# Mirrored blocks of a symmetrised matrix by DMA transposes

## The diff under test

The mirrored blocks are no longer transposed by TensorE and copied by ScalarE: the SP queue issues two DMA transposes per shell, SBUF to SBUF, one for each half, and the products wait for these. The PSUM tile `ft` goes, and the tile `tp` of the adjacency transposes has four banks instead of two. The hi halves move from GpSimd to ScalarE. The normalisation moves from VectorE to ScalarE, as one activation with scale and bias; GpSimd computes the bias (`shift2`) in two more operations per shell, and takes the negated copy of `g` from ScalarE. Shell 0 is finished ahead of the loop, its products come right after the transposes of shell 1, and 50 filler matmuls before step 2 go.

```diff
-    ROWS, COLS, XLN, DIAG = 4, 2, 4, 3
+    ROWS, COLS, XLN, DIAG, TP, MIRRORS = 4, 2, 4, 3, 4, 4
...
-        norm2 = sb("norm2", [P, 2, F], F32)
+        norm2 = sb("norm2", [P, 2, 2, F], F32)
...
-        tp = psum("tp", [P, 2, CW], F32)
-        ft = psum("ft", [P, 2, BPC, 2, P], F16)
+        tp = psum("tp", [P, TP, CW], F32)
...
-        PRODUCTS = [0, 0, 4, 4, 4, 4, 4, 3, 4, 3, 4, 3, 4, 3, 4, 3, 4, 5, 4]
-        steps, products_done = [], 0
+        PRODUCTS = [0, 0, 0, 4, 4, 4, 4, 4, 4, 4, 4, 4, 4, 4, 4, 4, 4, 4, 0]
+        steps, products_done = [], NCH
         for s in range(len(PRODUCTS)):
-            step = [("C", s - 2, 0)] if 0 <= s - 2 < NB - 1 else []
-            for i in range(NCH):
-                if s < NB and i < len(blocks_of(s)):
-                    step.append(("T", s, i))
-                if 0 <= s - 2 < NB - 1 and i < len(blocks_of(s - 1)):
-                    step.append(("M", s - 2, i))
+            step = [("C", s - 2, 0)] if 1 <= s - 2 < NB - 1 else []
+            turns = len(blocks_of(s)) if s < NB else 0
             due = [("P", p // NCH, p % NCH) for p in range(products_done, products_done + PRODUCTS[s])]
             products_done += PRODUCTS[s]
-            steps.append(step[:-1] + due[:1] + step[-1:] + due[1:])
+            for i in range(max(turns, len(due))):
+                step += [("T", s, i)] * (i < turns) + due[i:i + 1]
+            steps.append(step)
+
+        steps[1] = [("T", 1, 0), ("T", 1, 1), ("T", 1, 2), ("T", 1, 3), ("P", 0, 0), ("P", 0, 1), ("P", 0, 2),
+                    ("P", 0, 3), ("C", 0, 0)]
...
+            def mirror(k):
+
+                sp.wait_ge(lo_done, k + 1)
+                if k >= MIRRORS:
+                    sp.wait_ge(mirrored[k % MIRRORS], 32 * (k // MIRRORS))
+                for h in range(2):
+                    sp.dma_start_transpose(mat[:, k + 1:NB, h, k * P:(k + 1) * P], mat[:, k, h, (k + 1) * P:N]
+                                           ).then_inc(mirrored[k % MIRRORS], 16)
+
             for k in range(1, NB):
+                if k >= ROWS:
+                    mirror(k - ROWS)
                 load_shell(k)
                 if k == 1:
                     sp.dma_start(w_sb[:, :], W).then_inc(w_here, 16)
+            for k in range(NB - ROWS, NB - 1):
+                mirror(k)
...
-            def hi_half(k):
-
-                if k + 1 < NB:
-                    pool.wait_ge(relu_done, k + 1)
-                    nc.gpsimd.tensor_scalar(mat[:, k, 0, (k + 1) * P:N], row_part(k, k + 1, NB - 1 - k),
-                                            -1.0 / LO_UP, 1.0, ALU.mult, ALU.mult).then_inc(hi_done, 1)
...
+                pool.wait_ge(gain2_done, k + 1)
+                for b in range(2):
+                    nc.gpsimd.tensor_scalar(shift2[:, k, b:b + 1], mv2[:, k, b, 0:1], gain2[:, k, b:b + 1], -1.0,
+                                            ALU.mult, ALU.mult).then_inc(shift2_done, 1)
...
+            def g_neg2(k):
+
+                pool.wait_ge(ghi2_done, k + 1)
+                nc.gpsimd.tensor_scalar(g[:, :, k, 2, :], g[:, :, k, 0, :], -1.0 / LO_UP, 1.0, ALU.mult, ALU.mult
+                                        ).then_inc(gneg2_done, 1)
+
+            for s in range(NB + 2):
+                if s >= 3:
+                    g_neg2(s - 2)
+                if 1 <= s <= NB:
                     factors(s - 1)
                     copy_diag(s - 1)
+                if s == 1:
+                    g_neg2(0)
                 if s < NB:
                     variances(s)
-                    if s >= 1:
-                        hi_half(s)
...
-            def normalize2(k):
-
-                dve.wait_ge(gain2_done, k + 1)
-                if k >= 1:
-                    dve.wait_ge(glo2_done, k)
-                for b in range(2):
-                    nc.vector.tensor_scalar(norm2[:, b, :], xln[:, k % XLN, b, :], mv2[:, k, b, 0:1],
-                                            gain2[:, k, b:b + 1], ALU.subtract, ALU.mult).then_inc(norm2_done, 1)
-
             def g_lo2(k):
 
                 dve.wait_ge(ghi2_done, k + 1)
-                nc.vector.scalar_tensor_tensor(out=g[:, :, k, 1, :], in0=norm2[:, :, :], scalar=0.0,
-                                               in1=g[:, :, k, 0, :], op0=ALU.max, op1=ALU.subtract
-                                               ).then_inc(glo2_done, 1)
+                nc.vector.tensor_tensor(g[:, :, k, 1, :], norm2[:, k % 2], g[:, :, k, 0, :], ALU.subtract
+                                        ).then_inc(glo2_done, 1)
...
-            for s in range(NB + 2):
-                if s >= 2:
-                    normalize2(s - 2)
-                    if s - 2 < NB - 1:
-                        add_colsums(s - 2)
+            sums(0)
+            statistics2(0)
+            lo_half(0)
+            diagonal(0)
+            diagonal_lo(0)
+            g_lo2(0)
+            for s in range(1, NB + 2):
+                if s >= 3:
                     diagonal_lo(s - 2)
+                if 0 <= s - 2 < NB - 1:
+                    add_colsums(s - 2)
                 if s < NB:
                     sums(s, 0, 1)
-                if s >= 2:
+                if s >= 3:
                     g_lo2(s - 2)
                 if s < NB:
                     sums(s, 1)
-                if 1 <= s <= NB:
+                if 2 <= s <= NB:
                     lo_half(s - 1)
                 if s < NB:
                     statistics2(s)
-                if 1 <= s <= NB:
+                if 2 <= s <= NB:
                     diagonal(s - 1)
...
-            def mirror(k, i):
-
-                if i < len(blocks_of(k + 1)):
-                    j, n = blocks_of(k + 1)[i]
-                    c = f_before[k] + i
-                    act.wait_ge(matT_ready, c + 1)
-                    nc.scalar.activation(mat[:, j:j + n, :, k * P:(k + 1) * P], ft[:, c % 2, 0:n], ACT.Copy
-                                         ).then_inc(matT_stored, 1)
+            def hi_half(k):
+
+                if k + 1 < NB:
+                    act.wait_ge(relu_done, k + 1)
+                    nc.scalar.activation(mat[:, k, 0, (k + 1) * P:N], row_part(k, k + 1, NB - 1 - k), ACT.Copy,
+                                         scale=-1.0 / LO_UP).then_inc(hi_done, 1)
...
+                act.wait_ge(shift2_done, 2 * k + 2)
+                if k >= 2:
+                    act.wait_ge(glo2_done, k - 1)
+                for b in range(2):
+                    nc.scalar.activation(norm2[:, k % 2, b, :], xln[:, k % XLN, b, :], ACT.Relu,
+                                         scale=gain2[:, k, b:b + 1], bias=shift2[:, k, b:b + 1]
+                                         ).then_inc(norm2_done, 1)
                 act.wait_ge(norm2_done, 2 * k + 2)
-                nc.scalar.activation(g[:, :, k, 0, :], norm2[:, :, :], ACT.Relu).then_inc(ghi2_done, 1)
-                act.wait_ge(ghi2_done, k + 1)
-                nc.scalar.activation(g[:, :, k, 2, :], g[:, :, k, 0, :], ACT.Copy, scale=-1.0 / LO_UP
-                                     ).then_inc(gneg2_done, 1)
-
+                nc.scalar.activation(g[:, :, k, 0, :], norm2[:, k % 2], ACT.Copy).then_inc(ghi2_done, 1)
 
             for s in range(NB + 1):
-                if s >= 2:
-                    mirror(s - 2, 0)
-                    mirror(s - 2, 1)
+                if s == 1:
+
+                    g_hi2(0)
+                    diagonal_hi(0)
                 if s < NB:
                     relu(s)
+                    hi_half(s)
...
-            def mat_transposes(k, i, j, n):
-
-                c = f_before[k] + i
-                if c >= 2:
-                    pe.wait_ge(matT_stored, c - 1)
-                for b in range(n):
-                    for h in range(2):
-                        t = nc.tensor.transpose(ft[:, c % 2, b, h, :], mat[:, k, h, (j + b) * P:(j + b + 1) * P],
-                                                ident16[:, :])
-                t.then_inc(matT_ready, 1)
...
-                if s == 2:
-                    keep_warm(50)
                 for kind, k, i in step:
                     if kind == "T":
                         adj_transposes(k, i, *blocks_of(k)[i])
-                    elif kind == "M":
-                        mat_transposes(k, i, *blocks_of(k + 1)[i])
...
-                                pe.wait_ge(matT_stored, f_before[k - 1] + 1)
+                                pe.wait_ge(mirrored[(k - 1) % MIRRORS], 32 * ((k - 1) // MIRRORS + 1))
```

More of the change, by code:

```diff
@@ L62, in gnn_kernel @@
     t_before = [sum(len(blocks_of(s)) for s in range(k)) for k in range(NB + 1)]
-    f_before = [sum(len(blocks_of(s + 1)) for s in range(k)) for k in range(NB + 1)]
     with ExitStack() as ctx:
@@ L95, in gnn_kernel @@
         gain2 = sb("gain2", [P, NB, 2], F32)
+        shift2 = sb("shift2", [P, NB, 2], F32)
         y_in = sb("y_in", [P, NB], F32)
@@ L142, in gnn_kernel @@
         shell_done = sem("shell_done")
-        matT_ready = sem("matT_ready")
```

(32 more changed lines are left out.)

## The program it belongs to

```python
h = jnp.maximum(_layernorm(x, axis=-1), 0.0)
HW = jnp.einsum('bnf,fo->bno', h, W)
A_norm = jax.nn.relu((adj + adj.T) * 0.5)
D = jnp.sum(A_norm, axis=1)
D_safe = jnp.where(D > 0, D, 1.0)
d_inv_sqrt = jnp.where(D > 0, D_safe ** (-0.5), 0.0)
L_norm = jnp.eye(N) - d_inv_sqrt[:, None] * A_norm * d_inv_sqrt[None, :]
x = x + jax.nn.relu(jnp.einsum('nm,bmo->bno', L_norm, HW))
```

## The kernel as it stood

| what | us |
|---|---|
| median of 3 runs | 426.83 (426.74 to 428.06) |
| the profiled execution's span | 425.0 |
| TensorE busy | 402.6 (95%) |
| VectorE busy | 178.6 (42%) |
| GpSimd busy | 137.4 (32%) |
| ScalarE busy | 132.6 (31%) |
| DMA, all queues | 36.07 MB, mean 85 GB/s |

### One profiled run, no edit

How to read it: one execution, slowest core, us unless ns; L and a number is a source line. 1 busy time by engine, 2 the same in 40 slices (tenths; PEclk the granted TensorE clock), 3 DMA queues, 4 the chain that set the end, 5 groups by cost and what they waited for, 6 DMA issues and landing times.

```text
span 425.0 us, 7069 instructions
## 1 busy us (share of the span) xinstructions
PE 402.6 (95%) x2678; PEld 217.5 (51%) x2678; DVE 178.6 (42%) x553; ACT 132.6 (31%) x293; POOL 137.4 (32%) x183
## 2 busy tenths in 40 slices
PE   3888999988999999999999999999999999999996
PEld 2766666543544444444444444444444444444465
DVE  1599999974104700462026400650047004800002
ACT  2467888864510311131111311041104110411121
POOL 0245788774401531045104510451035201521120
PEclk9999999999999999999999999999999999999999
DMA  7997756402750014001400121011301140010001
GB/s 243 338 312 217 206 178 158 125 19 67 183 149 2 25 51 123 2 25 50 124 1 26 49 82 41 4 48 47 99 0 30 46 123 2 25 49 26 25 26 49
DMA packets 56457, 36.07 MB, mean 85 GB/s; under 512 B 1648, under 2 KB 54384, under 8 KB 56432
## 3 DMA queue, kind: packets, MB, share of 16 engines
q1 hardware_dynamic: 56432, 35.72, 29.1%
HBM read 27.33 MB, written 8.39 MB: 84 GB/s over the span
## 4 chain that ended last, share of the span: by engine, by line
PE 53%; DVE 30%; POOL 7%; issue 5%; ACT 2%; DMA 1%; SPq 1%; POOLq 0%; DVEq 0%; ACTq 0%
PE acc L745 15%; PE acc L747 15%; PE acc L746 15%; DVE stage L530 7%; DVE stats L518 4%; POOL rstd L380 4%; DVE mat L446 4%; DVE norm L464 3%; DVE stage L422 3%; PE acc L845 2%; DVE stage L510 2%; DVE mv L523 2%; PE tp L752 2%; DMA stage<-in_adj_dram 1%; PE tp L753 1%
## 5 line engine op out<-in xcount | busy, mean ns | idle before, releaser
L745 PE MATMUL acc<-mat,g 128*128 128x512 f16 x496 | 188.0, 379 | 1.6 <-DVE g L470 1.6
L747 PE MATMUL acc<-mat,g 128*128 128x512 f16 x496 | 188.0, 379 | 0.0
L746 PE MATMUL acc<-mat,g 128*128 128x512 f16 x496 | 188.0, 379 | 0.0
L510 DVE SCALAR_TENSOR_TENSOR stage<-stage,acc 128x512 f16<-128x512 f16 x31 | 21.2, 686 | 189.7 <-ACT stage L646 189.7
L747 PEld LDWEIGHTS acc<-mat,g 128*128 128x128 f16 x496 | 48.5, 98 | 58.5
L745 PEld LDWEIGHTS acc<-mat,g 128*128 128x128 f16 x496 | 48.6, 98 | 54.1 <-issue 2.5
L746 PEld LDWEIGHTS acc<-mat,g 128*128 128x128 f16 x496 | 48.5, 98 | 51.3
L372 POOL TENSOR_TENSOR stage<-stage 128x512 f32<-128x512 f32 x31 | 44.9, 1450 | 86.6 <-ACT stage L655 86.6
L655 ACT ACTIVATE stage<-tp,y_out 128x128 f32<-128x128 f32 x124 | 35.2, 369 | 88.6 <-PE tp L754 84.7
L646 ACT ACTIVATE stage<-acc 128x512 f16<-128x512 f32 x31 | 18.6, 601 | 85.5 <-PE acc L747 84.4
L530 DVE TENSOR_SCALAR stage<-stage,mv,gain 128x128 f32<-128x128 f32 x96 | 30.7, 395 | 22.6 <-POOL gain L382 22.6
(11 more groups left out here) (69 smaller groups left out, 358.6 us busy)
## 6 DMA issues: line engine op xcount, KB each, us to landing
stage<-in_x_dram SPq DMA_DIRECT2D x16, 512.0 KB, 5.1
out_dram<-stage SPq DMA_DIRECT2D x31, 256.0 KB, 2.3
stage<-in_adj_dram SPq DMA_DIRECT2D x9, 256.0 KB, 5.0
xln<-in_x_dram SPq DMA_DIRECT2D x16, 128.0 KB, 3.9
stage<-in_adj_dram SPq DMA_DIRECT2D x2, 896.0 KB, 8.1
stage<-in_adj_dram SPq DMA_DIRECT2D x2, 832.0 KB, 8.8
stage<-in_adj_dram SPq DMA_DIRECT2D x2, 768.0 KB, 8.5
stage<-in_adj_dram SPq DMA_DIRECT2D x2, 704.0 KB, 5.8
```

Source lines behind the costliest of these rows:

```text
L510: nc.vector.scalar_tensor_tensor(out=u16[:, j % 2, 1], in0=u16[:, j % 2, 0], scalar=U_DOWN, in1=acc[:, j, :], op0=ALU.mult, op1=ALU.subtra ...
L745: nc.tensor.matmul(acc[:, j, :], g[:, par, m, 0, :], mat[:, m, 0, cols], start=(m == 0), stop=False)
L746: nc.tensor.matmul(acc[:, j, :], g[:, par, m, 1, :], mat[:, m, 0, cols], start=False, stop=False)
L747: return nc.tensor.matmul(acc[:, j, :], g[:, par, m, 2, :], mat[:, m, 1, cols], start=False, stop=(m == NB - 1))
```

## Forecast, written ahead of the run

The prediction took VectorE to bound the kernel from 20 to 82 us, then a chain of short waits between GpSimd, VectorE and ScalarE to 105 us. It summed -15 + 7 + 3 = -5 to about 421.5 us, range 410 to 441.

## Measured

The edit cost 7.4% of the run time.

The changed kernel takes 457.63 us (456.27 to 462.17) where the kernel before takes 426.90 us: slower by a factor of 1.0737, 95% interval 1.0684 to 1.0790. The profiled execution's span is 455.1 us, beside 425.0 before.

What follows compares the result with a forecast made beforehand.

Steps and rivals of the forecast that it cites:

- VectorE loses 15 us before 82 us: First stage, 20 to 82 us: normalisation leaves VectorE, which bounds the kernel there; about 15 of 19.1 us removed, counted -15 us.
- GpSimd's chain grows by 0.6 us a shell: Chain of short waits, 82 to 105 us: GpSimd's 4 us a shell grows by some 0.6 us, +3 us over five shells.
- The transposes need 25 to 51 us of DMA time: First stage: transposes about fill 36.8 us free on the DMA engines; later adjacency loads give back half of VectorE's 15 us.
- The upper bound: DMA time of the 7.9 MB of transposes at half of the 309 GB/s that the loads reached: 51 us.
- The strongest way to the other side: First stage: transposes at half rate or less make the load queue the limit, about 437 us; slower had chance 0.40.

## Looking back

### Why the prediction was wrong

The prediction was 421.5 us (410 to 441), faster; measured were 457.63 us. (Its sum of -15, +7 and +3 us from 426.8 us gives 421.8 us; the 0.3 us change nothing.) The main cause is that the change put three limits on the first stage, one under the other, each of which alone costs 15 to 20 us, and that the load it took from VectorE was worth next to nothing in time. With all three limits taken out the kernel took 429.0 us, beside 427.3 us for the kernel before on that chip. That kernel has its products behind the transposes of a step, the negated copy of g on ScalarE, and no DMA transposes: its mirrored blocks are left out, and its products read row block 0 in their place. All else of the change is in it. With one of the limits put back it took:

| limit left in the kernel | us | above 429.0 |
|---|---|---|
| products between the transposes of a step | 449.0 | 20.0 |
| DMA transposes in the load queue | 447.8 | 18.8 |
| negated copy of g on GpSimd, at the head of its round | 444.2 | 15.1 |
| all three (the change) | 457.6 | 28.6 |

They do not add up, because the slowest one sets the pace of a shell and the others hide under it. So taking one out helped little or not at all: without the DMA transposes alone 458.1 us, with the order alone undone 454.6 us.

Point by point:

- **VectorE loses 15 us before 82 us, and the time was to follow (-15 us).** This step failed first. VectorE was full there, and the normalisation did leave it: without the three limits it was busy for 33.7 us of the 42 us from 40 to 82 us, before for 41.7. But of the 15 us at most 3.7 came out as time: the degree sum of shell 6 started at 55.6 us, before at 59.3. From shell 8 on the shells followed each other at 4.4 to 5.0 us, before at 3.7 to 4.6, and the lead was gone: the last degree sum started at 98.5 us, before at 98.9, and the last step of the stage in the chain of waits is a product at 103.9 us, before at 103.7. The next limit lay close under VectorE: a ring in which GpSimd's factors need the column sums of VectorE, and these stand behind work that needs GpSimd's factors of the shell before. A ring of this kind already bounded the last shells of the kernel before. A full engine showed what bounded the stage, not how much could be won.
- **The order of the work was left out of the sum.** The new step list sets the products of an older shell between the transposes of the newest. Before, all adjacency transposes of a step stood ahead of its products. In the trace TensorE runs its instructions in the order of its program, so a wait for g became a wait for the next shell's sums: 10.05 us a shell in the changed kernel; 9.02 us a shell, and 20.0 us in all, when it alone is left.
- **GpSimd's chain grows by 0.6 us a shell (+3 us).** For the operations that were priced this came out near its size: without the three limits, the last seven shells took 3.2 us more than before, with the two shift operations 0.50 us of a round. What was not priced was the wait in front of the negated copy: standing first in GpSimd's round, it waited 1.75 us for ScalarE in each shell, and a round took 5.97 us in place of 4.38 us with the copy back on ScalarE. The copy on GpSimd costs 15.1 us when it alone is left. How much of that is the wait and how much the copy's own 0.6 us a shell, no run tells.
- **The transposes need 25 to 51 us of DMA time, and loads that come late behind them give back half of the 15 us (+7 us).** The upper bound was close: 49.2 us of packet time, 160 GB/s. The Trainium skill's page "DMA: Bandwidth & Descriptors" (section "Latency and other measured facts") gives 261 GB/s for a DMA transpose with a non-contiguous middle dimension; the trace does not agree, and its 160 GB/s, taken beside the loads, decides here. What the sum had no term for is the time on the queue and the wait for the landing. The SP queue was taken for 64.6 us by 30 issues, with the adjacency loads and the next transposes behind them; and with the two rings gone TensorE stood for 16.0 us in front of products whose mirrored blocks had not landed, and for 3.4 us in front of adjacency transposes. The DMA transposes cost 18.8 us there, not 7.
- **The strongest way to the other side: the load queue becomes the limit, 437 us.** The mechanism is real, and was priced too low: with the DMA transposes as the only limit the kernel took 447.8 us. But it was not what set the changed kernel's time: without any DMA transposes it took 458.1 us. It is one of three limits, and the case of several at once had no place in the range.

What stays open: TensorE's granted clock fell to 0.83 to 0.93 in the windows of the first stage in which it stood idle for much of the time, before it was 1.00. The products in the ring then took 0.43 us each in place of 0.22. Six of them stand in a round of the chain, so by these rows the clock holds about 1.3 us of the 10 us on the products alone, an estimate. No run held the clock up, so its share of each limit's price was not measured. In the kernel without the three limits the clock was 1.00 from 40 us on. No run put back the 50 filler matmuls that the change took out, nor changed the ones that it kept. And no run tells whether the queue, in the issue, or the DMA engines, which were full from 20 to 82 us, hold the 18.8 us of the transposes.

### What to carry to other kernels

When work moves between engines, read the new program order of each engine for rings: an instruction that stands early in one engine's round and needs the end of another's sets a period that no busy time shows. Price a DMA by its issue on the queue, its transfer, the wait of what stands behind it in the queue, and the wait of the engine that needs what it brings. Before relieving a full engine, find the next ring under it in a stretch where that engine is not full: that ring, not the time taken off, says what can be won.

### What the runs showed of the hardware

- The issue of a DMA transpose held its queue for very different times. Of the first pair in the changed kernel, 15 blocks of 128x128 in float16 each, the first took 5.74 us and the second 1.63 us; the shortest of all 30, with one block, took 1.12 us. So the number of blocks alone does not set it; what does, no run shows. A plain load took mostly 0.4 to 0.6 us on the same queue.
- In the trace of the changed kernel the transposes moved 30,720 packets of 256 bytes, of 24.7 ns each on average; the packets of 512 bytes of its other DMAs took 29.1 ns. Half the bytes cost 85% of the time.
- ScalarE made a 128x128 normalisation in 0.48 us every time (0.477 to 0.493). VectorE in the kernel before took 0.34 us in the median but 0.64 us on average, with single ones of up to 1.77 us.
- The two levels of the clock showed in the matmuls: from 33 to 36.5 us in the changed kernel the granted clock was 0.50 (1.2 GHz), after a stretch from 25 to 30 us in which TensorE was busy for 1.78 of 5 us, and the 128x512 products of the chain followed each other at 0.43 us; from 140 to 160 us, where TensorE never stood idle, it was 1.00 (2.4 GHz), and they took 0.22 us.
